# A new issue order on every engine, products of ones between TensorE's first stages, and a second b2w buffer

**Profiler page.** The page is one execution under the profiler, slowest core; times in us unless marked ns, Lnnn a source line. Parts: engine busy times, 40 slices in busy tenths (PEclk is TensorE's granted clock), DMA queues, the critical chain, the costliest instruction groups (busy, mean ns, idle before and its releaser), DMA issues.

```text
span 91.3 us, 1968 instructions
## 1 busy us (share of the span) xinstructions
PE 80.5 (88%) x492; PEld 69.4 (76%) x492; DVE 72.7 (80%) x276; ACT 61.1 (67%) x162; POOL 42.8 (47%) x77
## 2 busy tenths in 40 slices
PE   4999992589999999999995999999999999998500
PEld 4975530267899888989994899989999989998400
DVE  1049999989999999999999479738485596599991
ACT  0560556756696498359386478587999996999370
POOL 0002178136715472133683007975909749777200
PEclk9999999956999999999999999999999999999997
DMA  1899800048505846944879300881497884030103
GB/s 36 228 365 230 252 13 0 0 112 237 173 0 129 243 154 142 245 139 116 241 233 316 138 4 8 220 251 50 122 277 234 193 231 155 4 114 7 61 0 115
DMA packets 12780, 13.22 MB, mean 145 GB/s; under 512 B 1248, under 2 KB 8288, under 8 KB 12768
## 3 DMA queue, kind: packets, MB, share of 16 engines
q1 hardware_dynamic: 12336, 12.82, 49.2%
q10 hardware_dynamic: 432, 0.26, 0.9%
HBM read 12.03 MB, written 1.05 MB: 143 GB/s over the span
## 4 chain that ended last, share of the span: by engine, by line
DVE 39%; PE 38%; issue 10%; DMA 4%; SPq 4%; ACT 1%; DVEq 0%
PE bank L369 16%; PE bank L354 15%; DVE k_inv L686 9%; DVE kv_sum L690 5%; DMA w1b<-in_w1b 4%; PE bank L313 4%; DVE k_sum L681 3%; DVE stats L721 3%; PE bank L323 2%; DVE o_t L704 2%; DVE res L715 2%; DVE kv_gate L697 2%; DVE last_stats L727 2%; SPq L240 1%; DVE neg_mean L737 1%
## 5 line engine op out<-in xcount | busy, mean ns | idle before, releaser
L354 PE MATMUL bank<-x_t,w1b 128*128 128x256 f32 x128 | 31.7, 384 | 0.9 <-DMA w1b<-in_w1b 0.9
L534 ACT ACTIVATE h_t<-bank,w1b 128x256 f32<-128x256 f32 x64 | 25.8, 474 | 5.3 <-PE bank L369 2.8
L369 PE MATMUL bank<-w,h_t 128*128 128x128 f32 x224 | 26.8, 276 | 0.0
L369 PEld LDWEIGHTS bank<-w,h_t 128*128 128x128 f32 x224 | 26.3, 192 | 0.6 <-issue 0.3
L354 PEld LDWEIGHTS bank<-x_t,w1b 128*128 128x128 f32 x128 | 22.7, 191 | 3.4 <-DMA w1b<-in_w1b 1.1
L1182 POOL TENSOR_TENSOR rstd<-var_eps,neg_half 128x2 f32<-128x2 f32 x22 | 15.9, 728 | 14.3 <-DVE var_eps L732 14.1
L686 DVE RECIPROCAL k_inv<-k_sum 128x256 f32<-128x256 f32 x8 | 14.0, 1747 | 0.0
L1174 POOL TENSOR_TENSOR kv<-k_exp,v_sb 128x256 f32<-128x256 f32 x8 | 5.9, 740 | 13.8 <-ACT v_sb L502 9.9
L1194 POOL TENSOR_TENSOR x_b<-x,b2c 128x256 f32<-128x256 f32 x8 | 6.1, 763 | 9.6 <-DVE b2c L804 9.6
L298 PE MATMUL bank<-xt,wkvqc 128*128 128x512 f32 x18 | 9.5, 649 | 0.0
L514 ACT ACTIVATE x<-res,shift,rstd 128x128 f32<-128x128 f32 x16 | 7.0, 485 | 3.7 <-POOL shift L1188 3.7
(11 more groups left out here) (66 smaller groups left out, 115.7 us busy)
## 6 DMA issues: line engine op xcount, KB each, us to landing
w1b<-in_w1b SPq DMA_DIRECT2D x16, 258.0 KB, 3.2
w<-in_w SPq DMA_DIRECT2D x16, 256.0 KB, 3.6
b<-in_b SPq DMA_DIRECT2D x16, 64.0 KB, 3.4
x_tok<-in_x SPq DMA_DIRECT2D x1, 896.0 KB, 7.5
out<-fin SPq DMA_DIRECT2D x7, 128.0 KB, 1.9
xt<-in_xt SPq DMA_DIRECT2D x3, 256.0 KB, 4.3
xt<-in_xt SPq DMA_DIRECT2D x2, 128.0 KB, 3.2
rows<-in_rows SPq DMA_DIRECT2D x1, 132.0 KB, 5.3
```

The source lines that it names most:

```text
L354: mm = pe.matmul(h_ps[k][half][:, (c % 2) * S:(c % 2 + 1) * S], w1b[s][:, c * D:(c + 1) * D], x1_t[b % R][:, :], start=True, stop=True)
L369: mm = pe.matmul(out_ps[k][:, t * D:(t + 1) * D], h_t[k][:, c, t * 128:(t + 1) * 128], w2[s][:, c, :], start=(c == 0), stop=(c == NF - 1))
L534: a = nc.scalar.activation(h_t[k][:, c, :], h_ps[k][half][:, (c % 2) * S:(c % 2 + 1) * S], ACT.Gelu, bias=w1b[TOP_K * (b % R) + k][:, F + ...
```

**Old kernel.**

| what | before |
|---|---|
| time, median of 3 runs | 93.61 us (93.07 to 93.61) |
| the profiled execution's own time | 93.2 us |
| its span | 91.3 us |
| mean granted TensorE clock | 0.976 |
| TensorE busy | 80.5 us (88%) |
| VectorE busy | 72.7 us (80%) |
| ScalarE busy | 61.1 us (67%) |
| GpSimd busy | 42.8 us (47%) |
| chain that ended last | VectorE 39%, TensorE 38%, issue 10%, DMA 4%, the DMA queue's engine 4% |

**Computes.**

```python
# x: (8, 256, 128); every product in float32
K = exp(x @ Wk); V = x @ Wv
S = cumsum(K * V, axis=1) / (cumsum(K, axis=1) + 1e-6)
x = layernorm(x + (S * sigmoid(x @ Wq)) @ Wc)

rw = softmax(x.mean(axis=1) @ Wr + br)           # one row per sequence
tk_w, tk_i = top_k(rw, 2); tk_w = softmax(tk_w)
h = gelu(x @ W1[e] + b1[e])                      # 128 -> 512, exact gelu
out = sum over the two e of tk_w * (h @ W2[e] + b2[e])   # 512 -> 128
y = layernorm(out + x) * gamma + beta
x = layernorm(x + y)
```

**Modification.** Every engine's list gets another order; no stage is dropped. On TensorE the projections of the head are reordered, `bridge_norm(0, 2)` and `bridge_norm(1, 6)` add eight products of ones ahead of the first two transpositions, into PSUM space that the transposition then overwrites (`bridge_attention` is defined but not called), the second attention output moves ahead of the first router, and the products of the later sequences trade places. VectorE's list is reordered throughout: in the head, each sequence's attention is finished sooner after its scan. ScalarE's and GpSimd's lists follow. The last `fetch` stands ahead of the first `store`. `b2w` becomes two buffers. The lists of ScalarE, of GpSimd's later half and of VectorE behind `find_experts(3)` are cut here.

```diff
@@ -97,7 +97,7 @@
         w2 = [sb(f"w2_{s}", [128, NF, D]) for s in range(R * TOP_K)]
         b2 = [sb(f"b2_{s}", [128, D]) for s in range(R * TOP_K)]
         h_t = [sb(f"h_t{k}", [128, NF, S]) for k in range(TOP_K)]
-        b2w = sb("b2w", [128, D])
+        b2w = [sb(f"b2w{p}", [128, D]) for p in range(2)]
         b2c = [sb(f"b2c{p}", [128, D]) for p in range(2)]
         x1_b2 = [sb(f"x1_b2_{p}", [128, NT, D]) for p in range(R)]
         x1_beta = [sb(f"x1_beta{p}", [128, NT, D]) for p in range(R)]
...
@@ -264,9 +264,9 @@
             fetch(4)
             fetch(5)
             fetch(6)
+            fetch(7)
             store(0)
             store(1)
-            fetch(7)
             store(2)
             store(3)
             store(4)
...
@@ -307,10 +307,22 @@
             def project_q(g):
                 project(g, 2, q_in_ps, q_tanh_ok)
 
-            def keep_warm(n):
+            def keep_warm(n, to):
 
                 for _ in range(n):
-                    pe.matmul(warm_ps, ones[:, 0:128], ones[:, 0:D], start=True, stop=True)
+                    pe.matmul(to, ones[:, 0:128], ones[:, 0:D], start=True, stop=True)
+
+            def bridge_norm(b, n):
+
+                if b > 0:
+                    pe.wait_ge(logits_ok, b)
+                keep_warm(n, x1t_ps[:, 0:D])
+
+            def bridge_attention(b, n):
+
+                if b > 0:
+                    pe.wait_ge(res1_ok, b)
+                keep_warm(n, attn_ps[:, 0:D])
 
             def attn_out(b):
 
...
@@ -386,90 +398,92 @@
                 mm.then_inc(last_out_in_ps[k][t], 1)
 
             pe.wait_ge(const_ok, 1)
-            keep_warm(WARM)
+            keep_warm(WARM, warm_ps)
             project_first(0, 0, k_in_ps)
+            project_first(0, 1, v_in_ps)
             project_first(0, 2, q_in_ps)
-            project_first(0, 1, v_in_ps)
+            project_first(1, 1, v_in_ps)
             project_first(1, 0, k_in_ps)
             project_first(1, 2, q_in_ps)
-            project_q(1)
-            project_first(1, 1, v_in_ps)
             project_v(1)
             project_k(1)
+            project_q(1)
+            attn_out(0)
             project_k(2)
-            attn_out(0)
+            project_q(2)
+            project_q(3)
+            project_k(3)
+            bridge_norm(0, 2)
+            transpose_x1(0)
+            attn_out(1)
+            router(0)
             project_v(2)
-            project_k(3)
             project_v(3)
-            transpose_x1(0)
-            router(0)
-            project_q(2)
-            attn_out(1)
-            project_q(3)
+            bridge_norm(1, 6)
+            transpose_x1(1)
             attn_out(2)
             up(0, 0, 0)
+            router(1)
             up(0, 0, 1)
-            transpose_x1(1)
             up(0, 1, 0)
-            router(1)
             up(0, 1, 1)
+            down(0, 0)
             attn_out(3)
-            down(0, 0)
             down(0, 1)
             transpose_x1(2)
             up(1, 0, 0)
             router(2)
             up(1, 0, 1)
+            up(1, 1, 0)
             attn_out(4)
-            up(1, 1, 0)
-            transpose_x1(3)
             up(1, 1, 1)
             down(1, 0)
+            transpose_x1(3)
             down(1, 1)
             router(3)
+            attn_out(5)
             up(2, 0, 0)
-            transpose_x1(4)
             up(2, 0, 1)
-            router(4)
-            attn_out(5)
             up(2, 1, 0)
             up(2, 1, 1)
             down(2, 0)
+            transpose_x1(4)
             up(3, 0, 0)
+            router(4)
             up(3, 0, 1)
-            down(2, 1)
-            up(4, 0, 0)
+            transpose_x1(5)
             up(3, 1, 0)
-            transpose_x1(5)
-            up(3, 1, 1)
             router(5)
             attn_out(6)
+            up(3, 1, 1)
+            down(2, 1)
             down(3, 0)
             attn_out(7)
+            transpose_x1(6)
+            up(4, 0, 0)
+            router(6)
+            up(4, 1, 0)
+            up(4, 1, 1)
             up(4, 0, 1)
-            up(4, 1, 0)
             down(3, 1)
-            up(4, 1, 1)
-            transpose_x1(6)
+            transpose_x1(7)
             up(5, 0, 0)
-            router(6)
+            router(7)
             up(5, 0, 1)
             down(4, 0)
+            up(5, 1, 0)
+            up(5, 1, 1)
             down(4, 1)
-            up(5, 1, 0)
-            transpose_x1(7)
-            up(5, 1, 1)
-            router(7)
-            down(5, 0)
             up(6, 0, 0)
             up(6, 0, 1)
+            down(5, 0)
+            up(6, 1, 0)
             down(5, 1)
-            up(6, 1, 0)
             up(6, 1, 1)
             up(7, 0, 0)
+            up(7, 0, 1)
             down(6, 0)
             down(6, 1)
-            up(7, 0, 1)
             up(7, 1, 0)
             up(7, 1, 1)
             down_last(0, 0)
...
@@ -794,7 +808,7 @@
                 for k in range(TOP_K):
                     dve.wait_ge(b2_in[TOP_K * (b % R) + k], 16 * (b // R + 1))
                 dve.wait_ge(w_top_ok, b + 1)
-                nc.vector.tensor_scalar(b2w[:, :], b2[TOP_K * (b % R)][:, :], w_top[b % R][:, 0:1], None,
+                nc.vector.tensor_scalar(b2w[b % 2][:, :], b2[TOP_K * (b % R)][:, :], w_top[b % R][:, 0:1], None,
                                         ALU.mult).then_inc(b2w_ok, 1)
 
             def sum_b2(b):
@@ -802,7 +816,7 @@
                 if b >= 2:
                     dve.wait_ge(x1_b2_ok, b - 1)
                 nc.vector.scalar_tensor_tensor(out=b2c[b % 2][:, :], in0=b2[TOP_K * (b % R) + 1][:, :],
-                                               scalar=w_top[b % R][:, 1:2], in1=b2w[:, :], op0=ALU.mult,
+                                               scalar=w_top[b % R][:, 1:2], in1=b2w[b % 2][:, :], op0=ALU.mult,
                                                op1=ALU.add).then_inc(b2c_ok, 1)
 
             def combine_first(b):
...
@@ -912,254 +926,254 @@
             invert_keys(0)
             sum_kv(0)
             gate_kv(0)
+            attend(0)
             sum_keys(1)
-            attend(0)
-            invert_keys(1)
+            sum_kv(1)
             add_x(0)
             pair_stats(0, res1[0], 0, res1_ok, 1)
+            gate_kv(1)
             add_eps(0, 0)
             negate_mean(0, 0)
+            invert_keys(1)
+            attend(1)
             sum_keys(2)
-            invert_keys(2)
-            sum_kv(1)
             sum_kv(2)
+            add_x(1)
             add_br(0)
             sort_logits(0)
             find_experts(0)
-            gate_kv(1)
-            gate_kv(2)
-            attend(1)
-            below_top(0)
-            attend(2)
-            sum_keys(3)
-            add_x(1)
             pair_stats(0, res1[1], 1, res1_ok, 2)
             add_eps(0, 1)
+            gate_kv(2)
             negate_mean(0, 1)
+            invert_keys(2)
+            attend(2)
+            below_top(0)
+            sum_keys(3)
             invert_keys(3)
+            add_x(2)
+            exp_denominator(0)
             sum_kv(3)
-            exp_denominator(0)
-            gate_kv(3)
-            sum_kv(4)
-            add_x(2)
-            attend(3)
             add_br(1)
             pair_stats(0, res1[2], 2, res1_ok, 3)
-            negate_mean(0, 2)
+            exp_inverse(0)
             sort_logits(1)
-            exp_inverse(0)
+            exp_sum(0)
+            gate_kv(3)
             find_experts(1)
-            sum_kv(5)
-            exp_sum(0)
-            add_eps(0, 2)
             exp_sum_inverse(0)
             below_top(1)
-            add_x(3)
+            add_eps(0, 2)
+            attend(3)
+            exp_gap(0)
+            sum_kv(4)
             sum_keys(4)
-            pair_stats(0, res1[3], 3, res1_ok, 4)
-            gate_kv(4)
-            add_eps(0, 3)
-            exp_gap(0)
-            invert_keys(4)
             exp_denominator(1)
             top_weights(0)
+            negate_mean(0, 2)
             exp_inverse(1)
+            weigh_b2(0)
+            gate_kv(4)
+            add_x(3)
+            sum_b2(0)
+            exp_sum(1)
+            invert_keys(4)
+            pair_stats(0, res1[3], 3, res1_ok, 4)
+            add_br(2)
+            attend(4)
+            sort_logits(2)
+            exp_gap(1)
+            add_eps(0, 3)
+            below_top(2)
+            exp_sum_inverse(1)
+            combine_first(0)
+            sum_kv(5)
+            find_experts(2)
+            combine_second(0)
+            top_weights(1)
+            exp_denominator(2)
             negate_mean(0, 3)
-            exp_gap(1)
-            weigh_b2(0)
-            attend(4)
-            add_br(2)
-            exp_sum(1)
-            sort_logits(2)
-            sum_b2(0)
+            weigh_b2(1)
             gate_kv(5)
-            below_top(2)
-            find_experts(2)
-            exp_sum_inverse(1)
+            sum_keys(5)
+            sum_b2(1)
+            invert_keys(5)
```

(294 more changed lines are left out.)

66 lines of the change are left out of this document (1 added, 65 removed).

**Predicted.** TensorE's almost gapless expert stream from 22.0 us, its start set by VectorE, plus a VectorE tail bounds the kernel; 1.3 + 0.9 - 0.5 = 1.7 us of 93.6 gives 91.9 us, range 90.2 to 93.9.

**After the run.** New time over old: 0.974, so faster.

The changed kernel takes 90.95 us, the median of 4 runs (90.55 to 91.46), against 93.35 us for the kernel before beside it (93.07 to 93.61). The ratio is 0.974, 95% interval 0.969 to 0.979: 2.4 us or 2.6% faster. The profiled execution took 90.57 us and its span is 88.8 us, 2.5 us less than before's 91.3 us.

What follows compares the result with a forecast made beforehand.

Steps and rivals of the forecast that it cites:

- the two terms that carry the gain: On TensorE: expert stream starting 1.3 us earlier, and the 0.93 us stall for the fifth sequence's weights going, 0.9 us.
- The stream starts 1.3 us earlier: Head: TensorE's expert products start at about 20.7 instead of 22.0 us, expert numbers of sequence 0 coming 0.8 us earlier.
- The added products of ones fill such gaps: TensorE's head: added products fill gaps like the 0.84 us wait before slow products at mean clock 0.80; no separate size.
- The stall for the fifth sequence's weights goes, 0.9 us: TensorE's 0.93 us stall goes, the products now coming behind two more downs and the last attention output: 0.9 us.
- An earlier stream waits for the fourth sequence's weights and gives back 0.5 us: Numbers of sequence 3 stay near 40 us, so TensorE's earlier stream waits there for weights, losing about 0.5 us.
- The way to the other side: VectorE finds experts of sequences 2 and 3 no sooner, TensorE stalls, tail ends later: 94.6 us; slower by over 1%: 0.12.
- The tail's order hardly changes: End of kernel: a VectorE tail of 12.2 us behind 79.1 us, its order hardly changing.
- The second b2w buffer takes away no wait: The b2 buffer takes away no wait; no size in the sum.

Runs made afterwards that it cites:

- the first four experiments: After without products of ones (ratio 0.970); before with products of ones (0.983); before with only the new head (0.997); before's head with the new order behind it (0.989).

**Why the prediction was right.**

Forecast were 91.9 us, 1.7 us less than before, in a range from 90.2 to 93.9, with 0.66 on faster by over 1%. Measured were 90.95 us against 93.35, 2.4 us less. The direction and the sizes of the two terms that carry the gain were right. One term was wrong and made the forecast too cautious, and the reason given for part of another, the products of ones, was wrong as well, so that its size came out partly by luck.

The main cause: TensorE's stream of expert products is the longest piece of the kernel, and it starts earlier (20.63 instead of 22.00 us) and no longer stands 0.93 us in front of the fifth sequence's weights. The earlier start alone brought nothing measurable, and the whole gain needs both parts of the order: the new order up to the first sequence's expert products gave 0.3% by itself, the new order behind that point 1.1% by itself, and both 2.6%. Moving one product alone, the fifth sequence's first (up(4, 0, 0)), behind work whose data was at hand, with all else as before, gave 1.2% (ratio 0.988, interval 0.979 to 0.997). The 0.3% of the new order up to there, the new head, is within its interval of nothing (ratio 0.997): the old order behind it took the time back at 25.7 us, for an attention output, and the weights of the fifth sequence came at 48.98 us anyway. Head and move together gave 2.1% (0.972 to 0.986). So did the move with products of ones in the old head (0.971 to 0.988), so the ratios don't show that the earlier start must come from the new head's order. Products of ones in the old head without the move gave a ratio of 0.983, but it rests on two executions and its interval, 0.970 to 0.997, holds nearly everything from no gain to more than the whole; in its trace the fifth sequence's product stood at 49.22 us, behind a wait of 1.01 us, though the stream had begun 0.62 us sooner than before.

- "The stream starts 1.3 us earlier": right, 1.37 us. The sum of its two causes can be read against the first exp, which came 0.15 us later in the trace of after. From there to the expert numbers of sequence 0 it took 12.01 us before and 11.29 us after, 0.72 us less; the forecast said 0.8. In all traces, five with the old head took 12.01 to 12.61 us and four with the new one 11.20 to 11.54 us. From the numbers to the first product it took 4.70 us before and 3.90 us after, 0.80 us less: before, the second and third attention outputs and a projection between them ran at the half clock, and TensorE itself was late, not the weights. With the old head and the clock at 1.00 this piece took 3.81 to 3.95 us in three traces. The forecast named this delay but read its clock, 0.80, from the mean of 20 to 25 us; from 19 to 22 us, where those products ran, the clock was 0.50. That fall isn't a fixed property of the kernel before, as the last section shows, and executions of it whose clock stayed near 1.00 were not faster, as they should not be if an earlier start by itself is given back at the fifth sequence's weights.
- "The added products of ones fill such gaps": true of the gap, wrong as a reason. Without the eight products of ones the changed kernel took 90.89 us (ratio 0.970, against 0.974 with them), and the clock stayed at 1.00 through a gap of 1.66 us. In the changed kernel they gave nothing that can be measured.
- "The stall for the fifth sequence's weights goes, 0.9 us": right, and shown alone by the moved product: the kernel before with that one product moved has a stream 0.91 us shorter (62.79 against 63.70). The forecast put it behind two more `down` stages, but one of these, `down(2, 1)`, stood ahead of it before as well; what is new ahead of it is `down(3, 0)`, half of the fourth sequence's `up` stages, and the seventh and eighth attention outputs.
- "An earlier stream waits for the fourth sequence's weights and gives back 0.5 us": this term of the sum was wrong. It rested on the numbers of sequence 3 staying near 40 us. They came at 37.94 us, 2.2 us sooner than before, and the lists show what left its path: two scans and a gating of sequence 6 stood ahead of the search before and stand behind it now; the weights were issued at 38.85 us and the product at 42.59 us met them without waiting. The 0.5 us was not given back, and it is the largest part of the distance from 1.7 us to the 2.50 us between the spans. The stream is a further 0.46 us shorter than the 0.93 us of the stall, of which 0.22 us is a transposition moved ahead of it, a term that the forecast did not have.
- The way to the other side that the forecast named, TensorE stalled for the weights of sequences 2 and 3 behind experts found no sooner: it didn't come; they were found at 31.6 and 37.9 us instead of 32.8 and 40.1, and neither product waited.
- "The tail's order hardly changes": nearly so. Behind TensorE's last product VectorE takes 5.86 instead of 5.60 us, 0.26 us against the gain. Counted as the forecast did, from where VectorE combines the seventh sequence (79.15 us before, 77.20 us after), the end takes 11.6 instead of 12.15 us, but that piece holds TensorE's last products as well.
- "The second b2w buffer takes away no wait": no wait in the code depends on which of the two buffers is used, and the second one only allows `weigh_b2(7)` ahead of `sum_b2(6)` in VectorE's own list. It wasn't run alone, nor were the last `fetch` ahead of the stores and the new lists of ScalarE and GpSimd; no trace here has TensorE wait for the eighth sequence's weights.

Not settled is how much is real of the last half per cent, between the new head with the one moved product (ratio 0.979) and the whole change (0.974): the intervals overlap, while the trace of the former has a wait of 0.65 us that the whole change hasn't.

**What to carry to other kernels.**

When several engines run fixed lists, an earlier start is worth only as much as the next wait behind it lets through: find the waits of the longest stream in order of time, and test the parts alone and together, because here 0.3% and 1.1% made 2.6%. A wait for a transfer on a busy in-order engine need not be the transfer's fault; it can be that of a list that asks for it too soon while other work with its data at hand stands behind it; moving one product cost nothing and gave 1.2%, nearly half of the gain (its interval runs from 0.3% to 2.1%). As the traces read, though no run had it alone: put the stage that frees a fetch ahead of bulk work that nobody waits for yet, and look for the opposite too: the fifth sequence's numbers could come 2.1 us later at no cost.

**What the runs showed that I had not expected.**

The clock did not follow the gaps as I thought. The kernel before, with idle times of 1.43, 0.56 and 0.84 us ahead of 18.5 us, fell to 0.50 at about 18.6 us and came back at 22 us; four of its windows:

```profile
18.00:19.00 1.00, 0.49 (x2) 0.49 (x3) 1.00 (x5) 0.45 (x2) 0.00 (x0) 0.81 0.00 0
19.00:20.00 1.00, 1.00 (x5) 0.78 (x4) 0.76 (x2) 0.82 (x2) 0.55 (x1) 0.50 0.49 70
20.00:21.00 1.00, 1.00 (x2) 0.34 (x1) 0.93 (x5) 0.00 (x0) 0.33 (x2) 0.50 0.85 225
21.00:22.00 1.00, 1.00 (x5) 0.85 (x4) 1.00 (x1) 0.60 (x2) 0.86 (x3) 0.50 0.79 210
```

The kernel with the head of before and the new order behind it had the same stages in the same places, idle times of 1.06, 0.56 and 0.83 us, and stayed at 1.00; the first two of these windows of it:

```profile
18.00:19.00 1.00, 0.43 (x1) 0.00 (x0) 1.00 (x5) 0.53 (x2) 0.00 (x0) 1.00 0.00 0
19.00:20.00 1.00, 0.74 (x5) 0.74 (x6) 1.00 (x4) 0.70 (x3) 0.00 (x0) 1.00 0.00 0
```

The kernel before with one product moved fell earlier, between 17 and 18 us, with gaps of 1.13, 0.56 and 0.83 us. One trace for each kernel can't say what decides it. But the kernel before seems to have done both by itself. Of its ten executions that the first four experiments' ratios rest on, three had a mean granted clock of 0.997 or 0.998, where the traced one had 0.976. A mean of 0.997 over 91.6 us leaves room for at most 0.6 us at the half clock, against some 3.4 us in the trace (an estimate from these figures). The three took 93.36, 93.39 and 94.03 us; the other seven, at 0.970 to 0.980, took 92.65 to 93.96 us, median 93.68. Three executions are few, but they show no sign of the 0.8 us that the low clock costs ahead of the first expert product.

The first exp came at 4.85 to 4.90 us in three traces and at 5.29 to 5.44 us in the six others, with the same first instructions; a start read from one trace is uncertain by that much.

The Trainium skill, in TensorE: Matmul & The Clock Gate, section "Part 1: The HAM clock gate", has the array at 1.2 GHz when idle and at 2.4 GHz once busy, and the number of slow matmuls at a kernel's start varying from run to run. The traces agree on the two levels, 0.50 and 1.00 in the windows, and, in the two kernels with the same head and in the executions above, the clock varies in the middle of a kernel too.
